# First stage of a two-layer decoder on eight cores: the mask row turned on chip, biases as rows, weights over two transfer queues, the key-value product moved ahead, ternary weights on VectorE

## The chip, the cores and the metric

The kernel runs on the eight cores of one Trainium2 chip. Each core computes one of eight sequences and exchanges nothing with the others; all weights are read by every core. The metric is device time in microseconds of the slowest core, as the median of several executions. Each core has TensorE (matrix products into PSUM), VectorE, ScalarE and GpSimd, and queues that issue transfers from memory: one on SyncE, one on ScalarE.

## What is computed

One sequence x of 128 tokens by 128 features and a context of 120 tokens pass through two layers of three blocks, each with a norm and a residual. What matters here is the first stage, linear attention and the cross attention behind it; in the second layer's last block the weights become ternary.

```python
def _L0_attn_ref(x, Wq, bq, Wk, bk, Wv, bv, Wo, bo):      # linear attention, 16 heads of 8
    kernel = lambda z: jax.nn.elu(z) + 1.0
    Q, K = kernel(x @ Wq.T + bq), kernel(x @ Wk.T + bk)
    V = x @ Wv.T + bv
    KV = jnp.einsum('bthd,bthe->bhde', K, V)
    Z = 1.0 / (jnp.einsum('bthd,bhd->bth', Q, K.sum(axis=1)) + 1e-06)
    out = jnp.einsum('bthd,bhde->bthe', Q, KV) * Z[..., None]
    return out @ Wo.T + bo
# cross attention, 16 heads of 64: q from x; k, v from the normed context and from x; softmax with a mask over the context
# last block: _ternary_linear, twice
    alpha = jnp.mean(jnp.abs(w))
    w_t = jnp.sign(w) * (jnp.abs(w) > 0.5 * alpha)
    w_q = w + jax.lax.stop_gradient(w_t - w)
x = x + _L0_attn_ref(_layernorm(x), ...)
x = x + _L0_xattn_ref(ctx, _layernorm(x), mask, ...)
x = x + _L0_ffn_ref(_layernorm(x), ...)                   # experts
x = x + _L1_attn_ref(_layernorm(x), ...)                  # retention
x = x + _L1_xattn_ref(ctx, _layernorm(x), ...)
x = x + _L1_ffn_ref(x, w_up, w_down)                      # ternary
```

## The kernel before

Each engine has a program of its own, written out by hand, and runs it strictly in the written order; semaphores are the only tie between engines (`pe.wait_ge(s["la_kf"], 1)` holds TensorE until VectorE has written k_f). So the order in an engine's program decides what stands behind a wait. Tokens or features lie on the 128 partitions, so nearly every tensor is one tile. PSUM is used as eight banks, `bank(i)`.

**Transfers** (the `block_.sync` function, from L302 on) are issued on SyncE's queue in this order: x (64 KB), context (60), `bias` (144; bias vectors repeated over 128 partitions), `lin` wk to wv (192), `lin` block to experts (144, with the output weight "wo" and the mask of heads "block"), the row "bo" (64), of `xat0` the pieces k, v, q (512 KB each), then the mask three times (once as a column `mask8`, twice as a row `mrow8`), xat0's "o", the remaining `rows`, `ffn`, and the weights of later blocks. ScalarE issues `con` (85.5 KB: identity and per-partition vectors).

**Linear attention.** VectorE takes the statistics of x, GpSimd the root (`root`, L1294), VectorE writes xn, TensorE turns it (`turn_h`), VectorE copies it as hT. Products with wk, wq and wv follow, each on top of a bias: `lay` puts a tile into PSUM by a product with the identity, `add_to` accumulates on it. VectorE and ScalarE apply elu+1 (k_f, q_f); k_f by v_1 gives the key-value matrix, VectorE masks it by heads into kv_b, two products by q_f give denominators and numerators, VectorE divides (o_T), and the product with "wo" (L343, on bank 0, where `lay` put x + bo, formed by GpSimd) ends the block. `context_keys(0)` and `context_keys(1)`, the products of the normed context c0T with the key weight k, stand among these in TensorE's program: the first ahead of k_f by v_1, the second behind it; `context_values(0)` stands ahead of the output product. Behind the output product VectorE turns the mask into 0 or -3e38 (`mrow`, `mcol`, L864 and L865), then takes the next statistics (L772).

**Cross attention** (`cross(a, stage)` in each engine's program; a=0 first layer, a=1 second). TensorE makes queries and keys of x for 16 heads (32 products of `xat_sb`), then values, then four units of four heads each: `guard` (a rough score whose maximum VectorE takes and negates), `scores`, `take_off` (the maximum is subtracted), exponentials on ScalarE, `sums` of the probabilities (GpSimd adds two tiles first, L1329), `weigh` (probabilities by values), inverses on ScalarE by Ln and Exp, `normalise` on VectorE, `project`. ScalarE has two other pieces between the exponentials of the units: `repeater()` (selector tiles for the experts, among them `sel`) after u=1 and `absolutes()` (absolute values of the `ffn` weights with their sums) after u=2.

**Ternary weights.** After the first cross attention TensorE sums the absolute values (`te_sum`), VectorE forms the thresholds, and GpSimd makes the ternary weights: five operations of 128 by 512 for "up" during the experts, five for "down" during retention (L1353 to L1361). Retention's rotations are products and adds on VectorE (L767, L764).

`keep_warm` issues products on a tile of ones whose result nobody reads.

## Time and profile before

| | |
|---|---|
| time before | 112.53 us, median of 3 runs (112.41 to 112.81) |
| the profiled execution's own time | 112.48 us |
| its span, first to last instruction, slowest core (core 4) | 110.9 us (all cores: 108.9 to 110.9) |
| busy on core 4 | TensorE 95.7 us (86%), VectorE 54.9, ScalarE 51.0, GpSimd 34.0 |
| granted TensorE clock, mean of the span | 0.951 to 0.998 of 2.4 GHz |
| transfers | 11.02 MB, nearly all in the first 42 us |

Busy TensorE here includes products that only keep it busy and products that wait in its pipeline, so 86% does not mean that TensorE sets the time. The profile's chain that ended last is of more use: it is followed back from the last instruction, at each step to what released it. By engine it is 56% TensorE, 13% VectorE, 9% issue (time in which an engine waited for nothing that the profile shows), 7% ScalarE, 7% transfers. In 40 equal slices of the span the granted clock shows 9 or more tenths but for the slices from 11 to 17 us (5 and 7) and around 22 to 25 us (5).

### The profile page before, as it was taken

How to read it: one execution, taken by the hardware profiler on the slowest of the kernel's cores; microseconds unless marked ns; L12 is line 12 of the kernel's file. 1: busy time of each engine (PE TensorE's matmuls, PEld its weight loads, DVE VectorE, ACT ScalarE, POOL GpSimd, SP SyncE). 2: the span in 40 equal slices, each digit the busy share in tenths (PEclk: the TensorE clock that was granted, in tenths of full speed). 3: DMA queues.
4: the chain of work that ended last, by engine and by line, in shares of the span. 5: the costliest groups of instructions: out<-in, count | busy, mean ns of one | idle time of the engine just before them, and what ended most of it. 6: DMA issues, size and time to landing. Idle time of an engine off the chain costs nothing.

```text
span 110.9 us, 2287 instructions; the slowest of 8 cores (108.9 to 110.9 us)
## 1 busy us (share of the span) xinstructions
PE 95.7 (86%) x725; PEld 71.3 (64%) x725; DVE 54.9 (49%) x169; ACT 51.0 (46%) x109; POOL 34.0 (31%) x38
## 2 busy tenths in 40 slices
PE   4962796399999989998999998995999998998990
PEld 1441772398768767865998974982954676574480
DVE  3483048206884711352678632695654397014332
ACT  1304095133448995167975100177930353554080
POOL 0211035200035060039998207983212100401000
PEclk9999579959999999999999999999999999999999
DMA  1899689999999710000000000000000000000000
GB/s 46 135 250 208 207 325 391 353 322 309 308 373 330 307 50 0 6 0 0 0 3 0 0 0 9 0 0 0 0 0 0 6 0 0 0 9 3 0 0 24
DMA packets 2878, 11.02 MB, mean 99 GB/s; under 512 B 442, under 2 KB 1458, under 8 KB 2226
## 3 DMA queue, kind: packets, MB, share of 16 engines
q1 hardware_dynamic: 2722, 10.79, 30.9%
q8 instruction: 6, 0.10, 0.3%
q10 hardware_dynamic: 144, 0.09, 0.3%
q14 instruction: 6, 0.05, 0.1%
HBM read 10.81 MB, written 0.07 MB: 98 GB/s over the span
## 4 chain that ended last, share of the span: by engine, by line
PE 56%; DVE 13%; issue 9%; ACT 7%; DMA 7%; SPq 2%; POOL 1%; POOLq 1%; DVEq 1%; ACTq 0%
PE psum L329 33%; DMA xat_sb<-xat 7%; PE psum L519 3%; PE psum L539 3%; PE psum L638 3%; DVE arena L764 2%; PE psum L548 2%; DVE nmax L885 2%; PE psum L501 2%; PE psum L487 2%; ACT ln_sum L1190 2%; PE psum L705 2%; DVE arena L767 1%; PE psum L349 1%; PE psum L490 1%
## 5 line engine op out<-in xcount | busy, mean ns | idle before, releaser
L329 PE MATMUL psum<-warm_b 128*128 128x512 bf16 (+1 forms) x70 | 18.6, 400 | 1.8 <-DVE warm_b L792 1.5
L329 PEld LDWEIGHTS psum<-warm_b 128*128 128x128 bf16 x70 | 7.0, 105 | 9.0 <-issue 4.6
L1329 POOL TENSOR_TENSOR p_s<-p_c,p_l 128x512 f32<-128x512 f32 x4 | 5.1, 1279 | 20.2 <-ACT p_l L1182 19.0
L1294 POOL TENSOR_TENSOR rstd<-ag,half_n 128x1 f32<-128x1 f32 x6 | 3.3, 552 | 21.6 <-DVE ag L777 17.4
L767 DVE TENSOR_TENSOR o_t<-psum,inverse 128x128 f32<-128x128 f32 x12 | 2.9, 286 | 12.8 <-ACT inverse L1194 12.8
L1103 ACT ACT_TABLE_LOAD x6 | 7.7, 1283 | 2.4 <-DVE v L806 2.3
L329 PE MATMUL psum<-hT,moe_sb 128*128 128x128 f32 (+1 forms) x68 | 8.4, 278 | 0.0
L329 PE MATMUL psum<-hT,xat_sb 128*128 128x128 f32 x48 | 7.5, 327 | 0.8 <-DVE hT L915 0.8
L329 PEld LDWEIGHTS psum<-hT,xat_sb 128*128 128x128 f32 x48 | 7.1, 239 | 1.4 <-issue 1.4
L329 PEld LDWEIGHTS psum<-hT,moe_sb 128*128 128x128 f32 (+1 forms) x68 | 7.8, 189 | 0.1
L885 DVE TENSOR_REDUCE nmax<-psum 128x4 f32<-128x992 f32 x6 | 7.1, 1186 | 0.5 <-PE psum L470 0.5
L1310 POOL TENSOR_TENSOR wv_lo<-xat_sb,wv_hi 128x512 fp32r<-128x512 f32 x3 | 3.8, 1271 | 10.7 <-ACT wv_hi L1129 10.7
L767 DVE TENSOR_TENSOR arena<-psum,rows_sb 128x512 f32<-128x512 f32 (+1 forms) x8 | 4.4, 554 | 3.5 <-PE psum L329 3.5
L1264 ACT ACTIVATE arena<-psum 64x512 f32<-64x512 f32 x2 | 1.2, 592 | 10.3 <-PE psum L329 10.2
L329 PEld LDWEIGHTS psum<-hT,ret_sb 128*128 128x128 f32 x48 | 5.4, 192 | 0.6 <-issue 0.6
L329 PE MATMUL psum<-hT,ret_sb 128*128 128x128 f32 x48 | 5.6, 276 | 0.1
L329 PE MATMUL psum<-c0T,xat_sb 128*128 128x120 f32 x16 | 3.6, 398 | 2.4 <-DMA xat_sb<-xat 2.4
L487 PE MATMUL psum<-aq,ak 64*120 64x128 f32 x48 | 5.2, 289 | 0.4 <-DVE nmax L885 0.4
L949 DVE SCALAR_TENSOR_TENSOR arena<-psum,con_sb,arena 128x128 f32<-128x128 f32 x16 | 4.7, 341 | 1.5 <-ACT arena L1243 1.5
L539 PE MATMUL psum<-p_c,v_c 120*64 120x128 f32 x48 | 5.0, 281 | 0.3 <-DVE o_t L767 0.3
L875 DVE CAST ak_r<-psum 128x512 fp32r<-128x512 f32 (+1 forms) x4 | 2.2, 558 | 6.0 <-PE psum L329 5.9
L487 PEld LDWEIGHTS psum<-aq,ak 64*120 64x120 f32 x48 | 3.6, 179 | 2.3 <-issue 2.3
(227 smaller groups left out, 212.3 us busy)
## 6 DMA issues: line engine op xcount, KB each, us to landing
xat_sb<-xat SPq DMA_DIRECT2D x4, 512.0 KB, 9.7
ret_sb<-ret SPq DMA_DIRECT2D x1, 2048.0 KB, 26.0
xat_sb<-xat SPq DMA_DIRECT2D x1, 1280.0 KB, 13.2
down_sb<-down SPq DMA_DIRECT2D x1, 1152.0 KB, 20.8
moe_sb<-moe SPq DMA_DIRECT2D x1, 1104.0 KB, 15.2
moe_sb<-moe SPq DMA_DIRECT2D x1, 1024.0 KB, 17.5
rows_sb<-rows SPq DMA_DIRECT2D x1, 632.0 KB, 11.7
ffn_sb<-ffn SPq DMA_DIRECT2D x1, 512.0 KB, 12.0
```

What stands on the lines that cost most here:

```text
L329: return mm(out, w, m, start=True, stop=True)
L487: mm(bank(b + h, rows=slice(0, S2))[:, i * S:(i + 1) * S], ak[half, p, 0:S2], aq[half, p, :], start=(i == 0), stop=False, skip_group_check ...
L519: last = mm(bank(7, 2 * S)[half, :], ones_f[0:rows_, 0:HD], p[0:rows_, 2 * h * S:2 * (h + 1) * S], start=(i == 0), stop=(i == len(parts) - 1),
L539: last = mm(weighed_in(a, u, i)[half, :], v[a][:, 4 * u + 2 * i + h, :], p[u % 2][0:rows_, at:at + S], start=((i == 0 or u == units - 1) a ...
L638: mm(bank(7, D), hw[:, j, i * S:(i + 1) * S], part(down, DOWN, "wd", (4 * j + i) * D, D), start=False, stop=False, skip_group_check=True)
L767: return V.tensor_tensor(out, a, b, ALU.mult)
L885: V.tensor_reduce(out, src, AX_X, ALU.max, negate=True).then_inc(s["at_max"], 1)
L949: V.scalar_tensor_tensor(out=out, in0=up, scalar=b, in1=g, op0=ALU.add, op1=ALU.mult)\
L1103: A(warm[:, at:at + 1], ones_f[0:1, 0:1], func)
L1294: P.tensor_tensor(rstd[:, 0:1], ag[:, 1:2], half_n[:], ALU.pow).then_inc(s["ln_rstd"], 1)
L1310: P.tensor_tensor(wv_lo[:, at], part(tile, table, "v", i * BANK, BANK), wv_hi[:, at].bitcast(F32), ALU.subtract).then_inc(s["wv_lo"], 1)
L1329: P.tensor_tensor(p_s[:], p_c[u % 2][:], p_l[u % 2][:], ALU.add).then_inc(s["at_added"], 1)
```

## The change

- Biases come as one row of one partition; `lay_bias` puts them into PSUM by a product of a row of ones with the row. The output bias is laid on top of x in PSUM (`lay(bank(0, D), x[:])`, then `lay_bias`), and GpSimd's addition x + bo is gone, as is its transfer.
- The mask comes as a row twice; the column load is gone. GpSimd turns the rows (two one-row operations behind the context's root), TensorE turns the row into a column by a product with a single one, ScalarE copies it to `mcol` between the two context gains.
- ScalarE's queue issues `lin` wk to wv and `xat0` k, behind `con`. SyncE's issues x, context, the bias row, the mask rows, `lin` block to experts, v, q, o and on as before.
- On TensorE the key-value product comes ahead of all products with context weights; `context_keys(0)` waits for the mask column and k and stands ahead of the output product, `context_keys(1)`, `context_values(0)` behind it, `context_values(1)` behind the turn of the next norm.
- VectorE writes `mrow`, p_c and ak_r constants ahead of xn, and the context statistics behind xn.
- In the first cross attention the sums of the last unit go to bank 1; `repeater()` goes behind the last inverse, `absolutes()` behind the first exponentials; the sum of absolute values is a product inside `weigh` of the second unit.
- Ternary weights are made on VectorE by three operations each (`ternary`): "up" and the first of "down" inside the first cross attention, the remaining two of "down" among the experts. GpSimd's ten operations are gone.

```diff
-            load(bias[:], bias_d, "bias_in")
-            piece(lin, lin_d, LIN, "wk", "wv", "lin_in")
+            load(bias[:], bias_d, "bias_in")
+            for at in (0, HD):
+                load(mrow8[at:at + 1, :], mask_d, "mask_in")
             piece(lin, lin_d, LIN, "block", "experts", "block_in")
-            piece(rows, rows_d, ROWS, "bo", "bo", "bo_in")
-            piece(xat0, xat0_d, XAT0, "k", "k", "k0_in")
             piece(xat0, xat0_d, XAT0, "v", "v", "v0_in")
             piece(xat0, xat0_d, XAT0, "q", "q", "q0_in")
-            load(mask8[:], mask_d, "mask_in")
...
+            def lay_bias(out, name, start=True):
+                return mm(out, ones_f[0:1, :], part(bias, BIAS, name), start=start, stop=False, skip_group_check=True)
...
-            lay(bank(2, D), part(bias, BIAS, "bk"))
+            lay_bias(bank(2, D), "bk")
+            lay_bias(bank(7, D), "bv")
...
-            pe.wait_ge(s["bias_ok"], 1)
-            lay(bank(0, D), resb[0][:])
+            keep_warm(BANK + 2 * S, 6)
-            pe.wait_ge(s["k0_in"], 16)
-            pe.wait_ge(s["cx_gain"], 1)
-            context_keys(0)
             pe.wait_ge(s["la_vf"], 1)
             pe.wait_ge(s["la_kf"], 1)
             one(bank(3, D + 1), k_f[:], v_1[:]).then_inc(s["la_kvsum"], 1)
-            context_keys(1)
+            lay(bank(0, D), x[:])
+            lay_bias(bank(0, D), "bo", start=False)
+            pe.wait_ge(s["mask_row"], 2)
+            one(bank(5, 1, slice(0, S2)), mrow[0:1, :], ones_b[0:1, 0:1]).then_inc(s["mask_col"], 1)
...
             pe.wait_ge(s["cx_gain"], 1)
-            pe.wait_ge(s["v0_in"], 16)
-            context_values(0, 7)
+            pe.wait_ge(s["mask_ok"], 1)
+            pe.wait_ge(s["k0_in"], 16)
+            context_keys(0)
             pe.wait_ge(s["block_in"], 16)
             pe.wait_ge(s["la_o"], 2)
             add_to(bank(0, D), o_T[:], part(lin, LIN, "wo")).then_inc(s["la_out"], 1)
+            context_keys(1)
+            pe.wait_ge(s["v0_in"], 16)
+            context_values(0, 7)
+            turn_h(XATT0, 3)
+            pe.wait_ge(s["cx_gain"], 2)
+            context_values(1, 4)
...
+                    if n == 1:
+                        pe.wait_ge(s["te_abs"], 2)
+                        one(bank(6, 2 * S + 2)[:, 2 * S:], ones_f[:], wabs[:])
...
-            context_values(1, 4)
-            keep_warm(BANK, 2)
-            turn_h(XATT0, 3)
...
             statistics(x[:]).then_inc(s["ln_var"], 1)
-            dve.wait_ge(s["ctx_in"], 16)
...
+            V.memset(mrow[:], 0.0).then_inc(s["mask_zero"], 1)
+            for i in range(2):
+                V.memset(p_c[i][96:128, :], 0.0).then_inc(s["at_zero"], 1)
+            V.tensor_copy(ak_r[:, :, KEYS:], wide(ones_f[:, 0:PADDED - KEYS], PAIRS[0]))
...
-            for at in (0, HD):
-                V.tensor_scalar(mrow[at:at + 1, :], mrow8[at:at + 1, :], -MASKED, MASKED, ALU.mult, ALU.add)
-            V.tensor_scalar(mcol[:], mask8[:], -MASKED, MASKED, ALU.mult, ALU.add).then_inc(s["mask_ok"], 1)
+            def ternary(i, name, steps):
+                w = part(ffn, FFN, name)
+                for step in steps:
+                    if step == 0:
+                        dve.wait_ge(s["te_thr"], 1)
+                        V.scalar_tensor_tensor(out=t_gt[i][:], in0=w, scalar=thr[:, i:i + 1], in1=w, op0=ALU.is_gt,
+                                               op1=ALU.subtract).then_inc(s["te_above"], 1)
+                    if step == 1:
+                        dve.wait_ge(s["te_above"], i + 1)
+                        V.scalar_tensor_tensor(out=t_lt[:], in0=w, scalar=thr_n[:, i:i + 1], in1=t_gt[i][:], op0=ALU.is_lt,
+                                               op1=ALU.subtract).then_inc(s["te_below"], 1)
+                    if step == 2:
+                        dve.wait_ge(s["te_below"], i + 1)
+                        V.tensor_tensor(w, w, t_lt[:], ALU.subtract).then_inc(s["te_all" if i else "te_up"], 1)
...
-                for u in range(units - 2, units):
-                    normalise(u)
+                if a == 0:
+                    ternary(0, "up", range(3))
+                normalise(units - 2)
+                if a == 0:
+                    ternary(1, "down", (0,))
+                normalise(units - 1)
...
             weighted(3)
+            dve.wait_ge(s["te_up"], 1)
+            ternary(1, "down", (1, 2))
             dve.wait_ge(s["mo_out"], 1)
...
             act.dma_start(con[:], con_d).then_inc(s["con_in"], 16)
+            for tile, src, (lo, hi), done in ((lin, lin_d, (LIN["wk"][0], sum(LIN["wv"])), "lin_in"),
+                                              (xat0, xat0_d, (XAT0["k"][0], sum(XAT0["k"])), "k0_in")):
+                act.dma_start(tile[:, lo:hi], src[:, lo:hi]).then_inc(s[done], 16)
...
-                    if a == 0 and u == 1:
-                        repeater()
-                    if a == 0 and u == 2:
+                    if a == 0 and u == 0:
                         absolutes()
                 inverses(units - 1)
+                if a == 0:
+                    repeater()
...
-            pool.wait_ge(s["bo_in"], 16)
-            biased(0, "bo")
+            pool.wait_ge(s["mask_in"], 32)
+            pool.wait_ge(s["mask_zero"], 1)
+            pool.wait_ge(s["cx_rstd"], 1)
+            for i, at in enumerate((0, HD)):
+                P.tensor_scalar(mrow[at:at + 1, :], mrow8[at:at + 1, :], -MASKED, MASKED, ALU.mult, ALU.add)\
+                    .then_inc(s["mask_row"], 1)
+                pool.wait_ge(s["mask_row"], i + 1)
+            root(XATT0)
             low_v(xat0, XAT0, 1)
-            root(XATT0)
...
-            ternary(0, "up")
             root(RETENTION)
             pool.wait_ge(s["ln_norm"], RETENTION)
             biased(3, "gnb")
-            ternary(1, "down")
```

## Rows read from the trace of the kernel before

**Rows 1.** Cores: span and mean granted TensorE clock, slowest and fastest core.
```profile
core 1: 108.9 us, clock 0.998
...
core 4: 110.9 us, clock 0.968
```
**Rows 2.** Chain that ended last, core 4, by time: start, length, what.
```profile
3.85 7.62 DMA xat_sb<-xat
...
11.72 3.83 PE psum L329 x18
...
17.13 0.72 DVE mrow L864
...
18.51 0.21 DVE st L772
```
**Rows 3.** Timeline, core 4, 3 to 18 us: start, length, engine, instruction, idle before.
```profile
3.81 0.20 DVE L777 BATCH_NORM_AGGREGATE ag<-st 128x2 f32<-128x9 f32 x1
...
6.46 1.03 DVE L828 MEMSET p_c<- 32x512 f32 x2 [0.16 <-issue]
...
7.19 0.46 PE L343 MATMUL psum<-lin_sb,hT 128*128 128x128 f32 x2 [0.87 <-DMA lin_sb<-lin]
...
9.00 0.29 DVE L841 SCALAR_TENSOR_TENSOR k_f<-psum,k_n 128x128 f32<-128x128 f32 x1
...
13.54 0.65 PE L329 MATMUL psum<-v,k_f 128*128 128x129 f32 x2
...
17.32 0.46 PE L343 MATMUL psum<-lin_sb,o_T 128*128 128x128 f32 x2 [0.47 <-DVE o_T L767]
```
**Rows 4.** Timeline of TensorE: queries and keys on core 4, then core 1.
```profile
21.38 5.44 PE L329 MATMUL psum<-hT,xat_sb 128*128 128x128 f32 x32 [0.77 <-DVE hT L915]
...
20.93 3.81 PE L329 MATMUL psum<-hT,xat_sb 128*128 128x128 f32 x32 [0.77 <-DVE hT L915]
```
**Rows 5.** Windows, core 4: stretch, busy PE, PEld, DVE, ACT, POOL, clock, DMA, GB/s.
```profile
20.90:24.80 3.90, 3.42 (x18) 3.45 (x19) 0.23 (x1) 1.40 (x3) 0.46 (x1) 0.62 0.97 321
```
**Rows 6.** Timeline, core 2: context keys, masked key sums, output product.
```profile
10.84 1.12 PE L329 MATMUL psum<-c0T,xat_sb 128*128 128x120 f32 x8 [1.82 <-DMA xat_sb<-xat]
...
12.30 0.29 DVE L848 TENSOR_SCALAR kv_b<-lin_sb,psum 128x128 f32<-128x128 f32 x1 [2.27 <-PE psum L329]
...
14.86 0.46 PE L343 MATMUL psum<-lin_sb,o_T 128*128 128x128 f32 x2 [0.47 <-DVE o_T L767]
```
**Rows 7.** Transfers, us to landing: k, v, q of core 4; k, core 5; ffn, core 4.
```profile
xat_sb<-xat SPq DMA_DIRECT2D x1, 512.0 KB, 7.6
...
xat_sb<-xat SPq DMA_DIRECT2D x1, 512.0 KB, 9.3
...
xat_sb<-xat SPq DMA_DIRECT2D x1, 512.0 KB, 10.2
...
xat_sb<-xat SPq DMA_DIRECT2D x1, 512.0 KB, 6.0
...
ffn_sb<-ffn SPq DMA_DIRECT2D x1, 512.0 KB, 12.0
```
**Rows 8.** Timeline, core 4: selector copy; VectorE after an idle stretch, twice.
```profile
35.78 1.89 ACT L1150 ACTIVATE sel<-lin_sb 96x2048 bf16<-96x2048 f32 x1
...
43.06 0.49 DVE L767 TENSOR_TENSOR o_t<-psum,inverse 128x128 f32<-128x128 f32 x2 [2.89 <-ACT inverse L1194]
...
65.91 0.30 DVE L772 BATCH_NORM_STATS2 st<-psum 128x6 f32<-128x128 f32 x1 [1.86 <-PE psum L667]
```
**Rows 9.** Timeline, core 4, retention; last, one form's durations min, median, max in ns.
```profile
74.60 1.27 POOL L1361 TENSOR_TENSOR ffn_sb<-ffn_sb,t_gt 128x512 f32<-128x512 f32 x1
...
74.63 1.79 DVE L764 TENSOR_TENSOR arena<-arena 128x512 f32<-128x512 f32 x1
...
75.34 0.59 ACT L1265 ACTIVATE arena<-psum 64x512 f32<-64x512 f32 x1
...
L767 DVE TENSOR_TENSOR diag<-con_sb,nmax x6: 691/692/694, 28.8 to 93.1; 128x512 fp32r<-128x512 f32 x6
```

More of the change, by code:

```diff
@@ L163, in build_program @@
         res = [sb(f"res{i}", [S, D]) for i in range(5)]
-        resb = {i: sb(f"resb{i}", [S, D]) for i in range(4)}
+        resb = {i: sb(f"resb{i}", [S, D]) for i in range(1, 4)}
         gk = sb("gk", [128, 3])
@@ L228, in build_program @@
         wabs, thr, thr_n = sb("wabs", [128, 2]), sb("thr", [128, 2]), sb("thr_n", [128, 2])
-        t_gt, t_lt = sb("t_gt", [128, DFF]), sb("t_lt", [128, DFF])
+        t_gt, t_lt = [sb(f"t_gt{i}", [128, DFF]) for i in range(2)], sb("t_lt", [128, DFF])
         t_abs = t_lt
@@ L376, in _ @@
             add_to(bank(1, S), part(lin, LIN, "wq"), hT[:]).then_inc(s["la_q"], 1)
-            lay(bank(7, D), part(bias, BIAS, "bv"))
             add_to(bank(7, D), hT[:], part(lin, LIN, "wv")).then_inc(s["la_v"], 1)
@@ L380, in _ @@
             tr(bank(4, S2), cn[:], ident[0:S2, 0:S2]).then_inc(s["cx_turned"], 1)
-            pe.wait_ge(s["bias_ok"], 1)
-            lay(bank(0, D), resb[0][:])
+            keep_warm(BANK + 2 * S, 6)
             halves = [slice(HD * h, HD * h + HD) for h in range(2)]
-            def context_keys(g):
-                for i in range(4):
-                    last = one(bank(5 + g)[:, i * S2:(i + 1) * S2], part(xat0, XAT0, "k", (4 * g + i) * 128, 128), c0T[:])
-                last.then_inc(s["cx_k0"], 1)
-            pe.wait_ge(s["k0_in"], 16)
-            pe.wait_ge(s["cx_gain"], 1)
-            context_keys(0)
             pe.wait_ge(s["la_vf"], 1)
@@ L408, in _, with context_keys @@
             one(bank(2, S), kv_b[:, 0:D], q_f[:]).then_inc(s["la_num"], 1)
+            def context_keys(g):
+                for i in range(4):
+                    last = one(bank(5 + g)[:, i * S2:(i + 1) * S2], part(xat0, XAT0, "k", (4 * g + i) * 128, 128), c0T[:])
+                last.then_inc(s["cx_k0"], 1)
             def context_values(i, b):
@@ L592, in _ @@
             one(bank(5, rows=slice(0, S2)), c1T[:], part(xat1, XAT1, "v")).then_inc(s["cx_v1"], 1)
-            lay(bank(6, E), part(bias, BIAS, "br"))
+            lay_bias(bank(6, E), "br")
             keep_warm(4 * BANK, 7)
@@ L829, in _ @@
             V.tensor_copy(ak_r[:, :, KEYS:], wide(ones_f[:, 0:PADDED - KEYS], PAIRS[0]))
+            dve.wait_ge(s["ln_rstd"], LINEAR + 1)
+            V.tensor_scalar(xn[:], x[:], ag[:, 0:1], rstd[:, 0:1], ALU.subtract, ALU.mult).then_inc(s["ln_norm"], 1)
+            dve.wait_ge(s["ctx_in"], 16)
+            link(V.bn_stats(cst[:], cx[:]))
+            link(V.bn_aggr(cag[:], cst[:]))
+            V.tensor_scalar(crstd[:, 0:1], cag[:, 1:2], EPS, None, ALU.add).then_inc(s["cx_var"], 1)
+            dve.wait_ge(s["ln_turned"], 1)
+            V.tensor_copy(hT[:], bank(0, S)).then_inc(s["h_ok"], 1)
+            dve.wait_ge(s["con_in"], 16)
+            for a in range(2):
+                V.tensor_scalar(gk[:, a:a + 1], vec(f"g_l{a}"), (1 + EPS) ** -0.5, None, ALU.mult)
+            V.tensor_scalar(gk[:, 2:3], vec("bq"), 1.0, None, ALU.add)
             dve.wait_ge(s["cx_rstd"], 1)
@@ L1134, in high_h @@
                 A(h_hi, hT[:], ACT.Copy).then_inc(s["h_hi"], 1)
-            context_keys(0)
+            for g in range(2):
+                context_keys(g)
             act.wait_ge(s["v0_in"], 16)
             high_v(xat0, XAT0)
-            context_keys(1)
             for i, b in enumerate((7, 4)):
@@ L1296, in biased @@
             def biased(i, name):
-                P.tensor_tensor(resb[i][:], res[i - 1][:] if i else x[:], row(name), ALU.add).then_inc(s["bias_ok"], 1)
+                P.tensor_tensor(resb[i][:], res[i - 1][:], row(name), ALU.add).then_inc(s["bias_ok"], 1)
             def low_h(n):
@@ L1429, in _layout @@
                     block=const["block"], experts=const["experts"]),
[L1430 to L1431 removed]
+        "bias": np.concatenate([a[k] for k in ("L0_attn_bk", "L0_attn_bv", "L0_ffn_br", "L0_attn_bo")])[None, :],
+        "rows": pack(ROWS, NROWS, bd_s=repeated(a["L0_ffn_bd_s"]), g_o0=repeated(a["L0_xattn_g_o"]),
                      b_o0=repeated(a["L0_xattn_b_o"]),
```

90 lines of the change are left out of this document (30 added, 60 removed).

## Prediction, made before the changed kernel was run

> **What bounds the kernel now.** I read the cores first: the spans run from 108.9 us on core 1 to 110.9 on core 4 [rows 1]. The time is that of the slowest core, so core 4 is the one to follow; its profiled execution took 112.48 us, 1.58 more than its span and 0.05 under the median of 112.53. Sums below are made against 112.48.
>
> Then the chain of waits of core 4. From 3.85 on it is one transfer for 7.62 us, then 3.83 us of TensorE at L329, and it comes to LayerNorm statistics only at 18.51 [rows 2]. The transfer is the key weight of the first cross attention ("k", 512 KB), for `context_keys(0)`. The timeline shows who queues behind it: k_f is written at 9.00 to 9.29, but the product k_f by v_1 starts at 13.54 [rows 3]. It needs nothing of that weight; TensorE's order puts it behind `context_keys(0)`. From 17.13 the chain is `mrow` (two one-row operations and one column): VectorE does the mask while the finished linear attention waits for its statistics [rows 2].
>
> Last, the queries and keys of the stage: 32 products in 5.44 us on core 4, 3.81 on core 1 [rows 4]. The granted clock explains it: over 20.9 to 24.8 it was 0.62 on core 4 [rows 5], a mixture of 1.2 and 2.4 GHz, while core 1 has 0.998 over its whole span [rows 1], 2.4 GHz; core 4's TensorE had been nearly idle just before. Core 4 ends this work at 26.82, core 1 at 24.74: 2.08 apart, as the spans are 2.0 apart. So everything after it costs every core the same, 84.1 us, and the forecast needs two things: when the slowest core ends its queries and keys, and what changes later.
>
> **Part 1: up to the linear attention.** The x branch loses its wait for the context, but three writes that stood after hT (`mrow`, p_c, ak_r) now stand ahead of xn. The two p_c memsets alone took 1.03 from 6.46 on [rows 3]; with the other two writes I count 1.6 us. The mean is known at 4.01 [rows 3]; the root on GpSimd takes about half of that time anyway, so xn starts near 5.6, some 0.8 later than before, and behind it VectorE has three context operations (0.8 us) before it can copy hT: hT at 6.95, first product at 7.1. Before, it started at 7.19, because it waited for `lin` [rows 3]. Here `lin` comes second on ScalarE's queue, issued about 1 us earlier. Net: nothing, 0.3 either way. Were the memsets not covered by the old `lin` wait, they would cost 0.85.
>
> k_f then stands at 9.2, as before. The product follows at once and kv_b at 9.8. On core 2, where TensorE blocked least, kv_b starts at 12.30 and the output product at 14.86 [rows 6]: 2.56 us. Between them TensorE now also lays x, the output bias and the mask column, some 1.0 us of small work of which I put 0.15 on the path. Output product: 12.5 at the earliest, against 17.32 [rows 3].
>
> **The waits that come with it.** GpSimd waits for the two mask rows, short transfers that move from behind q to ahead of `block`, then turns them by two one-row operations; queued behind them are the root of the next norm, not asked for before 13, and the low halves of the value weights, not before the values at 20. TensorE waits for these rows after the product, with the two products by q_f queued behind; on VectorE such a row took 0.2 to 1.0, so two end near 8.5 to 9.5, ahead of 10. ScalarE waits for the mask column with the second context gain and the key copies behind it, 0.3 at most. The two transfer issues on ScalarE (0.9 us) go ahead of a table load that is not needed before 8. I cost all of these at nothing; if the mask rows came late, each microsecond past 10 would be one on the path.
>
> **Part 2: the key weight moves in front of the output product.** `context_keys(0)` still waits for k and still stands ahead of the output product in TensorE's order. So that starts at the later of 12.5 and k's landing plus 1.2 (its eight products took 1.12 on core 2 [rows 6]). Landing is the unknown. Before, k landed at 3.9 + 7.6 = 11.5 on core 4, at 9.9 on core 5; v at 4.3 + 9.3 = 13.6 on core 4, q at 4.8 + 10.2 = 15.0 [rows 7]. Bounds: 9.9 (best k) and 13.6 (today's v). By bytes (sizes in the section on the kernel before): k had 1,265 KB issued up to and with it, v 1,777. Now k ends beside v in the other queue when 1,569 KB have moved (bias tiles and bo gone): 0.6 of the way from 11.5 to 13.6, 12.7. It is issued near 2.0 instead of 3.85 and ahead of v, so I take 12.2. The output product: 13.4.
>
> The Trainium skill, page "DMA: Bandwidth & Descriptors", section "Issuing engines are not separate DMA queues", speaks against this part: transfers issued by different engines run on the same 16 DMA engines and interleave, so a second issuer saves issue time only. By that rule k would land with v, and that is a rival below; no row of before shows two large transfers on two queues.
>
> **Part 3: from the output product to the queries.** Before: 17.32 to 21.38, 4.06 us. The mask (three VectorE operations) now lies on GpSimd and ScalarE, which takes off about 0.6: the output product ended at 17.78 [rows 3], and the chain has the statistics from 18.51 on [rows 2]. Behind the output product TensorE now has `context_keys(1)` (1.1), v's wait, one context value product (1.0), the turn, another (1.0): the last ends 0.2 after hT is ready. So 3.75: queries at 17.15. v must land by 14.9 and q by 17.1; both did before, and 208 KB less stands ahead of them. If v came later, each microsecond would be one on the path.
>
> **Part 4: clock.** TensorE is now busy nearly without a gap from k's landing to the queries, where core 4 idled. I take 3.81: queries and keys end at 20.96 instead of 26.82, **5.86 us earlier**. Bounds: 20.1 (k hidden), 24.0 (k at 13.6, low clock).
>
> **Part 5: inside the cross attention.** The selector copy (1.89 us [rows 8]) leaves the space between exponentials and goes behind the last inverse, where the context keys of the next layer are the first to ask for ScalarE, 2.5 us later. The absolute values move ahead of the second exponentials and delay them by about 0.5 (estimate); the chain does not feel it, since TensorE is busy with scores then. TensorE gains a two-column product (0.2). VectorE gets two threshold operations and four of 512 columns near 0.69: three (2.2 us with their waits) where it stands idle for 2.89 us ahead of the third unit's products at 43.06 [rows 8], one before the last unit's. Without that cover the three would cost 2.2. Net gain 0.1; bounds 0.4 lost, 0.4 won.
>
> **Part 6: ternary weights off GpSimd.** The remaining two operations (1.4 us) go into VectorE's idle 1.86 us ahead of the statistics at 65.91 [rows 8]; if that cover were gone they would cost 1.4. The gain is elsewhere. In retention GpSimd's last ternary step runs 74.60 to 75.87, and VectorE's add of two SBUF tiles, started at 74.63, takes 1.79 [rows 9]. The same size with two SBUF inputs takes 0.69 where nothing contends [rows 9]; 1.79 is 1.24 of waiting and 0.55. It ends at 76.42; ScalarE, which takes it next, is free at 75.93 [rows 9], so 0.5 is sure. An earlier add of the same form, also beside a ternary step, holds up ScalarE's previous pair as well; with both gone I count **0.9**, bounds 0.5 and 1.1.
>
> The Trainium skill, page "SBUF — State Buffer", section "SBUF: two separate sides", calls this port pair an exclusive lock: whoever starts second waits. The row agrees (the add ends 0.55 after GpSimd's step). The rule also cuts the other way: were VectorE's new operations to meet GpSimd's sum of probabilities in part 5, one would wait up to 1.28.
>
> **Sum:** 112.48 - 5.86 - 0.1 - 0.9 = 105.6; with the median 0.05 higher, **105.7**.
>
> **Rivals.** (a) *The second queue is no second way*: k lands at 13.6 with v, the output product at 14.8, queries end at 22.4: 107.1. For it: v is asked for at nearly the same time, and by bytes the two together need until then. Against: k is issued 1.85 us earlier. (b) *The clock falls on one core of eight*, as it did for 5.44 against 3.81: plus 1.6, 107.3. For it: the slowest counts, and most cores showed a low stretch in the first 26 us. Against: the idle stretches that went before are filled. (c) *k is early* (11.2 or less): the output product at 12.5, queries end at 20.1, 104.8; with the larger gain of part 6, 104.4. (d) *The change does not do what it says*: v or q land late enough to hold the queries until 20, and they end at 23.8 to 25.4 by the clock: 108.5 to 110.1. Against: q stood at 15.0. (e) *Slower*: the absolute values wait for `ffn`, and ScalarE now has them ahead of the second exponentials, so a late `ffn` stops the whole attention. It landed at 10.0 + 12.0 = 22.0 [rows 7]; the new place asks for it near 27. Each microsecond beyond is one lost; from 34.2 on the kernel is slower than before, and at 36 it takes 114.7. Against: no queue gets more bytes ahead of it.
>
> **How the numbers follow.** Forecast 0.52, (a) 0.15, (b) 0.17, (c) 0.10, (d) 0.03, (e) 0.03. The range 104.2 to 107.8 takes in the forecast, (a), (b) and (c), and leaves out (d), (e) and (a) together with (b). About 0.3% is what a measurement can tell from no change; only (e) is slower, and between (d) and (e) lies the little that is no change: faster 0.95, within 0.02, slower 0.03.
>
> **What would show it.** Right: kv_b starts before 10.3 on all cores; the output product starts within 1.4 us of k's landing, or at 12.5; no `mrow` on VectorE; queries in 3.8 to 4.3 us; both retention adds below 0.8. Wrong: the output product waits for k beyond 13.5 (a); the granted clock falls below 0.7 in a stretch that holds queries or context products on the slowest core (b); TensorE waits for v or q (d); ScalarE waits for `ffn` (e). If the time falls under 104, another saving than these was missed, most likely in the cross attention.

## The result, and the profile after it

The changed kernel takes 106.97 us (median of four runs, 106.52 to 107.23), 0.9495 of the time before, with a 95% interval of 0.9429 to 0.9561. The prediction was 105.7, its range 104.2 to 107.8: the sign and the range held, the middle was 1.3 us short. Medians are over all executions, while the ratios leave out slow ones (one die's cores at a lower clock, or over 1.5% above the fastest of the same kernel), so a ratio can differ from that of the medians. The profiled execution took 107.12. Its cores, first the fastest, then the slowest (before: [rows 1]):

```profile
core 2: 103.2 us, clock 0.993
...
core 3: 105.6 us, clock 1.000
```

The chain that ended last, core 3, start of it (start, length, what; before: [rows 2]):

```profile
1.07 2.48 DMA x_sb<-x
...
12.88 2.12 PE psum L328 x10
...
15.44 2.78 PE psum L328 x10
18.33 4.59 PE psum L328 x34
```

The transfer of 7.62 us and the mask are gone from it. What stands there now is TensorE, almost without a break. The timeline of core 3 over the same stretch (start, length, engine, instruction, idle before; before: [rows 3, 4]):

```profile
3.64 0.29 DVE L774 BATCH_NORM_STATS2 st<-x_sb 128x6 f32<-128x128 f32 x1 [1.37 <-DMA x_sb<-x]
...
9.77 0.29 DVE L841 SCALAR_TENSOR_TENSOR k_f<-psum,k_n 128x128 f32<-128x128 f32 x1
10.23 0.77 PE L328 MATMUL psum<-v,k_f 128*128 128x129 f32 x2
...
13.10 1.90 PE L328 MATMUL psum<-c0T,xat_sb 128*128 128x120 f32 x8
14.79 0.65 PE L346 MATMUL psum<-lin_sb,o_T 128*128 128x128 f32 x2
...
19.11 3.81 PE L328 MATMUL psum<-hT,xat_sb 128*128 128x128 f32 x32
```

And the same on core 2, where no stretch is slow (before: [rows 6]):

```profile
10.78 0.29 DVE L848 TENSOR_SCALAR kv_b<-lin_sb,psum 128x128 f32<-128x128 f32 x1 [1.34 <-DMA lin_sb<-lin]
...
11.75 1.12 PE L328 MATMUL psum<-c0T,xat_sb 128*128 128x120 f32 x8
13.22 0.46 PE L346 MATMUL psum<-lin_sb,o_T 128*128 128x128 f32 x2 [0.35 <-DVE o_T L769]
...
16.76 3.81 PE L328 MATMUL psum<-hT,xat_sb 128*128 128x128 f32 x32
```

Three things are to be seen. The key-value product follows k_f at once, at 10.23 instead of 13.54. Eight context key products take 1.12 us on core 2 and 1.90 on core 3. Core 5 takes the same 1.90 for them, and its granted clock reads 0.50 from 11 to 15 us, which is 1.2 GHz; that core 3 ran at 1.2 GHz too is read from its durations (its six groups from the key-value product to the output product take the times of core 5, within 0.01), since its own clock row reads 1.00 (see the last section). Core 3 ends its queries and keys at 22.92, core 2 at 20.57. Of these 2.35 us, 0.43 is x, which lands later on core 3: VectorE begins x's statistics at 3.64 there and at 3.21 on core 2. And core 2 waits 1.34 us for `block`, which nobody waited for before. No core waits for k. The transfers of core 2, issue to landing (before: [rows 7]); k is issued at 1.99, `block` at 2.87:

```profile
xat_sb<-xat ACTq DMA_DIRECT2D x1, 512.0 KB, 7.6
lin_sb<-lin ACTq DMA_DIRECT2D x1, 192.0 KB, 4.1
lin_sb<-lin SPq DMA_DIRECT2D x1, 144.0 KB, 7.7
```

Retention on core 3 (before: [rows 9]): both adds of two SBUF tiles take 0.69, with no GpSimd work beside them.

```profile
64.34 0.29 DVE L1023 COPY hT<-psum 128x128 f32<-128x128 f32 x1 [0.55 <-PE psum L358]
67.70 0.69 DVE L766 TENSOR_TENSOR arena<-arena 128x512 f32<-128x512 f32 x1
70.38 0.69 DVE L766 TENSOR_TENSOR arena<-arena 128x512 f32<-128x512 f32 x1
...
73.01 1.09 ACT L1298 ACTIVATE r_v<-psum 128x512 f32<-128x512 f32 x2
```

### The profile page after: what moved, and what is told of

Read it like the earlier page. It is cut to its first block, busy times and chain, and to the rows that moved or that the text cites. A ratio compares the mean times of both kernels' runs of the same rounds, so it can differ in the third digit from the quotient of the medians.

```text
span 105.6 us, 2282 instructions; the slowest of 8 cores (103.2 to 105.6 us)
## 1 busy us (share of the span) xinstructions
PE 97.6 (92%) x729; PEld 72.6 (69%) x729; DVE 56.9 (54%) x172; ACT 51.1 (48%) x110; POOL 19.9 (19%) x29
## 4 chain that ended last, share of the span: by engine, by line
PE 76%; DVE 8%; issue 5%; ACT 4%; DMA 2%; POOLq 1%; DVEq 0%; ACTq 0%
PE psum L328 41%; PE psum L547 5%; PE psum L506 3%; PE psum L492 3%; PE psum L640 3%; PE psum L556 3%; PE psum L346 3%; PE psum L524 3%; DMA x_sb<-x 2%; DVE nmax L897 2%; PE psum L495 2%; PE psum L342 2%; PE psum L707 2%; PE psum L352 1%; PE psum L358 1%
## 5 line engine op out<-in xcount | busy, mean ns | idle before, releaser
L328 PE MATMUL psum<-warm_b 128*128 128x512 bf16 (+1 forms) x71 | 19.4, 408 | 1.7 <-DVE warm_b L794 1.5
L328 PEld LDWEIGHTS psum<-hT,xat_sb 128*128 128x128 f32 x48 | 5.5, 192 | 1.2 <-issue 1.2
L328 PE MATMUL psum<-hT,xat_sb 128*128 128x128 f32 x48 | 5.8, 278 | 0.0
L1273 ACT ACTIVATE arena<-psum,con_sb 128x128 f32<-128x128 f32 x16 | 4.5, 362 | 1.2 <-PE psum L328 1.2
L495 PE MATMUL psum<-aq,ak 64*128 64x128 f32 x48 | 4.8, 272 | 0.0
## 6 DMA issues: line engine op xcount, KB each, us to landing
xat_sb<-xat SPq DMA_DIRECT2D x1, 1280.0 KB, 13.6
```

The source lines that it names most:

```text
L328: return mm(out, w, m, start=True, stop=True)
L495: mm(bank(b + h)[:, (2 + i) * S:(3 + i) * S], ak[half, p, S2:KEYS], aq[half, p, :], start=False, stop=False, skip_group_check=True)
L1273: A(si[:, j, i * S:(i + 1) * S], bank(1 + j % 2)[:, i * S:(i + 1) * S], ACT.Silu, bias=vec("bg", 4 * j + i)).then_inc(s["mo_silu"], 1)
```

## The experiments

The theory after this reading: the gain comes from the product no longer standing behind k (as forecast), and what is missing was lost because TensorE runs at 1.2 GHz up to about 17 us on the slowest core ("theory C"). Its rivals were that k's landing still sets the stage, that the late `block` does, and that the late x does. Every ratio below is to the kernel before on the same chip; the changed kernel has 0.9495 (0.9429 to 0.9561).

**One queue.** Both weights of ScalarE's queue go back to SP's.

```diff
+            piece(lin, lin_d, LIN, "wk", "wv", "lin_in")
             piece(lin, lin_d, LIN, "block", "experts", "block_in")
+            piece(xat0, xat0_d, XAT0, "k", "k", "k0_in")
...
-                act.dma_start(tile[:, lo:hi], src[:, lo:hi]).then_inc(s[done], 16)
```

> The changed kernel with the two weights of ScalarE's queue (wk to wv, and k) put back into SP's queue, in the old order; the rest is as changed. Theory L (k's landing sets the output product, as in the prediction): k lands near 11.5 to 11.8, 2 us later than its 8.6 to 9.9 in the changed kernel, and the time rises by the same: about 108.5 to 109. Theory C (on the slowest core TensorE is the bound from 6.2 us on, at 1.2 GHz until about 17 us; k has room): keys(0) starts at 13.1 on that core, so k at 11.8 is still early; block lands near 7.5 to 8.5 instead of 10 to 10.8, the wait of 0.5 to 1.3 us for it ahead of kv_b is gone on cores 1, 2 and 4, and the time is 106.7 to 107.3.

Measured: 106.56 us, 0.9498 (0.9429 to 0.9566), the time of the changed kernel. k now lands 4.4 to 7.9 us after its issue near 3.8 to 4.0, so between 8.2 and 11.7; core 3, x and `block` on it:

```profile
3.38 0.29 DVE L776 BATCH_NORM_STATS2 st<-x_sb 128x6 f32<-128x128 f32 x1 [1.12 <-DMA x_sb<-x]
...
12.08 1.90 PE L330 MATMUL psum<-c0T,xat_sb 128*128 128x120 f32 x8
```

```profile
lin_sb<-lin SPq DMA_DIRECT2D x1, 144.0 KB, 3.3
```

`block` comes 3.3 us after its issue instead of 7.0 on core 3 with two queues, its wait is gone, and no keys are held up by k. As a mean of the cores k landed only 0.8 us earlier with two queues (9.2 instead of 10.0), and `block` 3.7 us later. x itself, the first transfer on SP's queue in either kernel, can come later too: in the eight traces with a second queue the last core begins x's statistics at 3.86 to 4.54, in the five with one queue at 3.36 to 3.69. So the second queue moved landings about and was worth nothing. The Trainium skill, page "DMA: Bandwidth & Descriptors", section "Issuing engines are not separate DMA queues", says that transfers run on the same 16 DMA engines and interleave, whichever engine started them. The traces agree in that what k gained, `block` and x lost. Theory L, that of the prediction, falls.

**`block` on ScalarE's queue,** between lin and k.

```diff
-            piece(lin, lin_d, LIN, "block", "experts", "block_in")
...
+                                              (lin, lin_d, (LIN["block"][0], sum(LIN["experts"])), "block_in"),
```

> The changed kernel with the piece block to experts issued on ScalarE's queue between lin and k, instead of on SP's. Theory B (the late block is what was missed): the time falls by the wait, 0.5 to 1.3 us, to 105.7 to 106.5. Theory C (TensorE at 1.2 GHz is the bound on the slowest core): kv_b stops waiting for block on every core and starts near 9.6 to 10.3 on cores 1, 2 and 4, but the slowest core had no such wait; 106.7 to 107.1. k lands later by about 0.4 and is still not waited for.

Measured: 108.0 us, 0.9598 (0.948 to 0.9717). Both expectations missed, though the interval overlaps that of the changed kernel, so a loss of time is not shown. kv_b waits for no transfer any more, but k lands 11.0 us after its issue on core 5, and now it is waited for on cores 0, 2 and 5 (core 5 here):

```profile
13.63 2.03 PE L327 MATMUL psum<-c0T,xat_sb 128*128 128x120 f32 x8 [0.73 <-DMA xat_sb<-xat]
```

So the rule of the prediction (the later of the two inputs) holds, and k's slack is what the changed kernel has in hand: it lands between 8.6 and 9.9 and is asked for between 11.6 and 13.3.

**More warm-up products,** and **none** (three groups taken out).

```diff
-            keep_warm(BANK + 2 * S, 6)
+            keep_warm(3 * BANK, 6)
             turn_h(LINEAR, 0)
...
-            keep_warm(BANK + 2 * S, 6)
+            keep_warm(2 * BANK + 2 * S, 6)
```

> The changed kernel with 768 columns of warm-up products more ahead of the first turn and 512 more ahead of the key-value product. Theory C (low clock between 6.5 and 17 us): if the added products keep TensorE at 2.4 GHz, context keys take 1.1 instead of 1.9 on all cores, the queries start at 16.8 to 17.3 on all, and the time is 104.9 to 105.6; if the clock falls all the same, the added products stand in the way: 107.0 to 107.6. Theory X (the late landing of x on the slow cores is what they lose): no change or slower by 0.3, clock up or not.

> The changed kernel without the three groups of warm-up products between the first stretch of TensorE and the key-value product (ahead of the first turn, ahead of the first projection, behind the context's turn). Theory C: every core falls to 1.2 GHz near 5 to 7 us, the fast cores join the slow ones (queries start at 18.5 to 19.5 on all, against 16.8 to 19.1), and the slowest is little changed or up to 0.7 later, as it was at 1.2 GHz already: 106.8 to 107.7, with the spans of the cores closer together. Theory X (the clock has no part in the loss): removing products from a TensorE that is busy makes the time 0.3 to 0.8 shorter, 106.2 to 106.7.

Measured with more: 0.9391 (0.9279 to 0.9503), 106.59 us; the profiled execution took 105.14. There all eight cores run their keys in 1.12 (core 6 is slow up to 10.6 us, no other past 6.5); queries start at 15.7 to 17.2. Core 3 with more, then core 3 with none:

```profile
10.73 1.12 PE L328 MATMUL psum<-c0T,xat_sb 128*128 128x120 f32 x8
...
15.73 3.81 PE L328 MATMUL psum<-hT,xat_sb 128*128 128x128 f32 x32
```

```profile
13.97 1.90 PE L328 MATMUL psum<-c0T,xat_sb 128*128 128x120 f32 x8
...
19.39 3.81 PE L328 MATMUL psum<-hT,xat_sb 128*128 128x128 f32 x32
```

With none: 107.32 us, 0.9539 (0.9488 to 0.9591); keys(0) take 1.90 on all eight cores, and the spans lie between 104.0 and 105.9 (changed kernel: 103.2 to 105.6). The durations are as theory C has it: with work added ahead of them the same products take 1.12 on every core, with work taken away 1.90. In time the fuller kernel can't be told from the changed one by this run alone (the intervals overlap; its four executions are 105.14, 106.0, 107.18 and 107.57, and single cores in them still came in at 104.5 to 106.0); the last experiment settles that. Theory X, the late x, falls as the main cause. A part of it stays: 0.43 us on core 3 of the changed kernel, and in the run with none core 3, the slowest, begins x's statistics at 4.54, other cores from 3.15 on.

**TensorE's order alone,** in the kernel before.

```diff
-            pe.wait_ge(s["k0_in"], 16)
-            pe.wait_ge(s["cx_gain"], 1)
-            context_keys(0)
...
             one(bank(3, D + 1), k_f[:], v_1[:]).then_inc(s["la_kvsum"], 1)
-            context_keys(1)
...
+            pe.wait_ge(s["k0_in"], 16)
+            context_keys(0)
             pe.wait_ge(s["block_in"], 16)
             pe.wait_ge(s["la_o"], 2)
             add_to(bank(0, D), o_T[:], part(lin, LIN, "wo")).then_inc(s["la_out"], 1)
+            context_keys(1)
```

> The kernel before with one part of the change alone, TensorE's order: the key-value product, the two products by q_f, context keys(0), the output product, context keys(1), context value 0, in this order. Mask, transfers, bias tiles and ternary weights stay as before. Theory O (the order carries nearly all of the gain): the output product starts at k's landing (9.9 to 11.6 in the kernel before) plus 1.2 to 1.9, near 13 to 14 instead of 17.3; the queries start near 18 to 19.5 and take 3.8; time = 107.0 + 0.9 (retention) + 0.5 (last sums) + 0.6 (mask) = 109.0, range 108.3 to 109.8. Theory Q (order without the second queue and the smaller bias tiles is held up by k): the output product near 15, time above 110.

Measured: 112.85 us, 1.006 (1.0014 to 1.0106). Theory O missed altogether, and Q as well, since the output product starts at 12.5 to 14.6, as O had it. The timeline of core 5 shows what took the place of the wait:

```profile
13.30 0.65 PE L343 MATMUL psum<-lin_sb,o_T 128*128 128x128 f32 x2
15.30 2.49 POOL L1307 TENSOR_TENSOR wv_lo<-xat_sb,wv_hi 128x512 fp32r<-128x512 f32 x2 [6.92 <-ACT wv_hi L1126]
16.07 1.80 DVE L861 TENSOR_SCALAR mrow<-mrow 1x120 bf16<-1x120 uint8 x2 [3.12 <-DMA mrow<-mask]
...
17.95 0.29 DVE L769 BATCH_NORM_STATS2 st<-psum 128x6 f32<-128x128 f32 x1
...
20.91 5.44 PE L329 MATMUL psum<-hT,xat_sb 128*128 128x128 f32 x32 [0.78 <-DVE hT L912]
```

The output product is 4 us earlier than in [rows 3], and VectorE then waits 3.12 us for the mask's transfer, whose place is behind q; its two one-row operations fall beside GpSimd's two low halves and take 1.80; the statistics come at 17.95, half a microsecond ahead of [rows 2]; and behind the idle stretch the queries take 5.44. (The edit leaves the turn of the next norm and the second context value product where they were, so it is not the whole of the changed kernel's order.) On cores 0, 1 and 6 the mask lands in time, and another wait stands in its place, of 2.6 to 3.0 us: xn, the normalised input of the next stage, needs the root, which GpSimd takes only behind the two low halves (`wv_lo`, what is left of the value weights after ScalarE's rounded `wv_hi`). Core 1:

```profile
17.68 0.34 DVE L785 TENSOR_SCALAR xn<-res,ag,rstd 128x128 f32<-128x128 f32 x1 [2.97 <-POOL rstd L1291]
```

**Order, mask transfers behind `block`, and GpSimd's root ahead of the low halves,** in the kernel before; and **the root alone put back** in the changed kernel.

```diff
             piece(lin, lin_d, LIN, "block", "experts", "block_in")
+            load(mask8[:], mask_d, "mask_in")
...
-            low_v(xat0, XAT0, 1)
             root(XATT0)
+            low_v(xat0, XAT0, 1)
```

> The kernel before with TensorE's order of the earlier run, and two small moves beside it: the three mask transfers stand right behind block on SP's queue (the mask itself stays three operations on VectorE), and GpSimd takes the root of the next norm ahead of the low halves of the value weights. Theory J (the order alone gained nothing because the mask rows landed at 15.1 and the root stood behind 2.5 us of GpSimd work; parts that only pay together): mask operations at o_T's end near 13.5, statistics near 14.5, queries from 17.5 to 18.5 on the slowest core in 3.8 to 4.5 us, end near 22 to 23; with 84.1 us behind that and 1.6 around the span 107.7 to 108.9. Rival: something else of the change (bias rows, second queue) carries the gain, and this stays above 110.5.

> The changed kernel with one line moved back: on GpSimd the root of the next norm stands behind the low halves of the value weights again. Theory J: ScalarE hands over the high halves only near 16 to 19 us, behind the copies of the context keys, and GpSimd then works 2.5 us, so the root comes at 19 to 22 instead of 15 to 16.5; the queries start 3 to 5 us later, after an idle TensorE, which may add up to 2.6 at 1.2 GHz: 110 to 113.5. Rival (the place of the root is without weight, as the prediction had it at nothing): 106.8 to 107.3.

The first: 110.34 us, 0.9821 (0.9737 to 0.9905), a gain, but less than J expected. The mask now costs nothing, and the root follows the statistics; but the output bias, a transfer behind the mask's, holds up TensorE ahead of the product on the slowest cores (core 5; then its xn, which falls beside GpSimd's low halves, started at 17.61):

```profile
10.51 0.53 POOL L1295 TENSOR_TENSOR resb<-x_sb,rows_sb 128x128 f32<-128x128 f32 x1 [3.47 <-DMA rows_sb<-rows]
11.18 0.76 PE L339 MATMUL psum<-resb,con_sb 128*128 128x128 f32 x2 [0.84 <-POOL resb L1295]
...
17.75 1.21 DVE L785 TENSOR_SCALAR xn<-res,ag,rstd 128x128 f32<-128x128 f32 x1 [0.80 <-POOL rstd L1291]
```

The changed kernel lays the bias from its own row and has no such wait. Two more things keep this run above the changed kernel: xn takes 1.21 instead of 0.35 beside the low halves on seven of eight cores, and on core 1 xn is ready near 16.5 but turned only at 18.83, behind context value products that the changed kernel puts behind the turn. What each of the three costs was not measured apart. The second: 114.13 us, 1.0126 (1.0063 to 1.019), above even J's range, and slower than the kernel before. One line moved costs 7.2 us. Core 3, timeline and one window (busy times, then clock, DMA share, GB/s):

```profile
19.17 2.48 POOL L1340 TENSOR_TENSOR wv_lo<-xat_sb,wv_hi 128x512 fp32r<-128x512 f32 x2 [9.33 <-ACT wv_hi L1159]
21.62 0.53 POOL L1324 TENSOR_TENSOR rstd<-ag,half_n 128x1 f32<-128x1 f32 x1
22.26 0.35 DVE L790 TENSOR_SCALAR xn<-res,ag,rstd 128x128 f32<-128x128 f32 x1 [5.86 <-POOL rstd L1324]
...
24.70 5.21 PE L328 MATMUL psum<-hT,xat_sb 128*128 128x128 f32 x32
```

```profile
23.00:27.00 4.00, 4.00 (x14) 2.90 (x14) 0.41 (x1) 1.08 (x3) 0.45 (x1) 0.50 0.97 338
```

The root waits in GpSimd's order for high halves that ScalarE hands over only behind the context key copies; TensorE idles 4.4 us and its queries run at 1.2 GHz.

**The mask back on VectorE,** its rows and column loaded ahead of `block`.

```diff
+            load(mask8[:], mask_d.rearrange("o k -> k o"), "mask_in")
...
-            one(bank(5, 1, slice(0, S2)), mrow[0:1, :], ones_b[0:1, 0:1]).then_inc(s["mask_col"], 1)
...
+            for at in (0, HD):
+                V.tensor_scalar(mrow[at:at + 1, :], mrow8[at:at + 1, :], -MASKED, MASKED, ALU.mult, ALU.add)
+            V.tensor_scalar(mcol[:], mask8[:], -MASKED, MASKED, ALU.mult, ALU.add).then_inc(s["mask_ok"], 1)
```

> The changed kernel with the mask back on VectorE, two rows and a column behind o_T; GpSimd's two operations, TensorE's mask column and ScalarE's copy of it are gone, and context keys(0) does not wait for the mask. Theory M (prediction): the three operations (0.7 us) stand between o_T and the statistics, of which the output product covers 0.6 at full clock and up to 1.2 at 1.2 GHz; so between 0.6 later on fast cores and 0.2 earlier on slow ones (TensorE loses the column, 0.2): 106.8 to 107.4. Rival: the mask's 0.6 us is lost in full on the slowest core: 107.5 to 107.8.

Measured: 107.85 us, 0.9618 (0.9529 to 0.9707), which the interval can't part from the changed kernel. On core 7, the slowest, the three operations stand in the shadow of the output product:

```profile
14.60 0.44 DVE L865 TENSOR_SCALAR mrow<-mrow 1x120 bf16<-1x120 uint8 x2
...
15.16 0.65 PE L348 MATMUL psum<-lin_sb,o_T 128*128 128x128 f32 x2
15.91 0.30 DVE L775 BATCH_NORM_STATS2 st<-psum 128x6 f32<-128x128 f32 x1 [0.70 <-PE psum L348]
```

So where its rows have landed and GpSimd is idle beside it, the mask on VectorE adds nothing ahead of the statistics on this core; what it cost before went with its late landing and with GpSimd beside it. (On cores 1, 2 and 5 kv_b now waits 1.3 to 2.1 us for `block`, which stands behind one transfer more; that this is the 0.9 us of the median was not tried.)

**The ternary steps back on GpSimd,** five operations for each weight, where they were.

```diff
-                    ternary(0, "up", range(3))
...
+            ternary(0, "up")
             root(RETENTION)
             pool.wait_ge(s["ln_norm"], RETENTION)
             biased(3, "gnb")
+            ternary(1, "down")
```

> The changed kernel with the ternary steps of both weights back on GpSimd (five operations each, the first weight behind the context keys of the second layer, the second ahead of the value weights); thresholds, absolute values and selector copy stay where the change put them. Theory P (the prediction's price, GpSimd and VectorE in each other's way in retention): both adds of 128x512 go from 0.69 back to 1.7 to 1.8, and the time from the projections of retention to its values is 0.9 longer: 107.7 to 108.0. Rival: the steps on VectorE cost as much in the cross attention as they save here: 106.7 to 107.2.

Measured: 108.43 us, 0.9656 (0.9577 to 0.9735). On core 2 of it:

```profile
64.41 0.29 DVE L1017 COPY hT<-psum 128x128 f32<-128x128 f32 x1 [0.55 <-PE psum L358]
67.77 1.75 DVE L766 TENSOR_TENSOR arena<-arena 128x512 f32<-128x512 f32 x1
70.82 1.79 DVE L766 TENSOR_TENSOR arena<-arena 128x512 f32<-128x512 f32 x1
...
74.00 1.08 ACT L1292 ACTIVATE r_v<-psum 128x512 f32<-128x512 f32 x2
```

From hT to the values 9.59 us, against 8.67 in the changed kernel: 0.92, the price of theory P. The median rose by 1.46. Of the rest, 0.36 is a longer gap behind the second attention, between GpSimd's root of the mean square and VectorE's use of it (98.45 to 98.91 here, 97.43 to 97.53 on core 3 of the changed kernel); why it is longer stays open. The Trainium skill, page "SBUF — State Buffer", section "SBUF: two separate sides", calls the port pair that VectorE and GpSimd share an exclusive lock. The traces agree: besides these adds (1.79), a mask row pair takes 1.80 beside GpSimd's low halves and 0.44 alone, an xn 1.21 and 0.35, and each ends 0.1 to 0.6 us behind the GpSimd step beside it.

**The last unit's sums back in bank 7.**

```diff
-            return bank(1 if u == UNITS[a] - 1 else 7, 2 * S)
+            return bank(7, 2 * S)
...
-                    if 0 < u < units - 1:
+                    if n:
```

> The changed kernel with the sums of each attention's last unit back in bank 7, behind the logarithm of the unit before. Theory S (the prediction left this edit out of the second attention): in the second attention the last sums start 0.4 later and wait for ln_sum again; the time from its last exponentials to the statistics goes from 5.0 to 5.5 us, and the whole is 0.4 to 0.6 longer, or up to 1.0 if the first attention loses as well: 107.3 to 107.9. Rival: the 0.5 us between the exponentials of the second attention and its statistics came from elsewhere: 106.8 to 107.1, with no such wait.

Measured: 107.21 us, 0.9552 (0.9494 to 0.9609), not to be told from the changed kernel. In the second attention the time from the last exponentials to the statistics was 5.49 before, is 5.02 in the changed kernel and 5.19 here:

```profile
95.54 0.59 ACT L1182 ACTIVATE p_l<-psum 128x512 f32<-128x512 f32 x1
...
101.03 0.30 DVE L1073 BATCH_NORM_STATS2 st<-psum 128x6 f32<-128x128 f32 x1 [0.74 <-PE psum L548]
```

```profile
90.71 0.59 ACT L1212 ACTIVATE p_l<-psum 128x512 f32<-128x512 f32 x1
...
95.73 0.30 DVE L1093 BATCH_NORM_STATS2 st<-psum 128x6 f32<-128x128 f32 x1 [0.80 <-PE psum L556]
```

The wait for the logarithm came back (0.38 ahead of the sums), but only 0.17 of the 0.47 reached the end. Where the other 0.3 of the gain comes from stays open.

**A better version:** one queue, and warm-up products of 2048 and 1536 columns at the two places.

```diff
-            keep_warm(BANK + 2 * S, 6)
+            keep_warm(4 * BANK, 6)
             turn_h(LINEAR, 0)
...
-            keep_warm(BANK + 2 * S, 6)
+            keep_warm(3 * BANK, 6)
```

> Two edits that did not hurt alone, put together on the changed kernel: both weights back on SP's queue (block lands early), and more warm-up products, 2048 columns ahead of the first turn and 1536 ahead of the key-value product. Theory C: with block early and TensorE at 2.4 GHz on all cores the queries start at 15.7 to 16.7 everywhere: 104.2 to 105.4. If single cores still fall to 1.2 GHz: a median of 105.5 to 106.8. Rival (no use of the clock): 106.8 to 107.5.

Measured: 105.23 us (six runs, 104.26 to 107.17), 0.9304 (0.9251 to 0.9358), below the changed kernel's interval. It differs from the one-queue run (0.9429 to 0.9566) only in its warm-up products, and the two intervals don't meet: so the filling of TensorE's gaps is shown in time too. In its profiled execution every core runs its keys in 1.12, queries start at 15.8 to 16.3, and the spans lie within 0.4 us:

```profile
core 2: 102.7 us, clock 1.000
...
core 4: 102.3 us, clock 1.000
```

## Why the prediction held, and where it missed

Made against the profiled execution the sum was 105.6, and 107.12 came: 1.52 more. It splits by the prediction's own steps.

**Part 2 failed.** It had k land at 12.2, bounds 9.9 to 13.6, and set the output product by it. k landed between 8.6 and 9.9, at or under the lower bound, and nothing waited for it; v came 3.2 to 4.0 us behind it on every core. The step that failed is the reckoning by bytes, which took k to share evenly with v from issue on; what really came late in the shared transfers was `block` (6.9 to 7.7 us after its issue), which the step did not follow. Of rival (a) the heading holds, since a single queue gives the same time, but not its mechanism: k landed far ahead of v, and not with it at 13.6. Rival (c) had its condition come true (k at 11.2 or less), and its sum then ends the queries and keys at 20.1; core 2 came near it with 20.57, the slowest core ended 2.82 us later. That the total lies so near the forecast is in part luck: with the early k the output product was due at 12.5 and not at 13.4, and these 0.9 us hid as much of what follows.

**Parts 1 and 4, the clock.** On core 3 hT came at 7.02 (forecast 6.95), but four products that lay biases stand behind the turn in TensorE's program, which the prediction put at nothing; they took 1.22 (0.71 on core 2), and with a warm-up product they held the first projection to 7.89 instead of 7.1. k_f was put at 9.2 and came at 9.77 on core 3 (8.54 on core 2), the laid work of 0.15 became 0.7 ahead of the denominator (kv_b's first part ends at 11.40, the product by q_f starts at 12.08), keys took 1.90 instead of 1.1, and the output product stood at 14.79 instead of 13.4. It then took 4.32 to the queries, against 3.75 (core 2: 3.54). The step that failed is "TensorE is now busy nearly without a gap from k's landing to the queries", taken as a reason for the full clock there: core 3 was busy and still took the times of the lower one. Part 4's own number, 3.81 for queries and keys, came out on all eight cores. Together the slowest core ended them at 22.92 instead of 20.96: 1.96 lost, which is rival (b) in its effect (its 1.6 us) but 10 us earlier in the stage, in the context keys and not in the queries. The runs with more and with fewer warm-up products show this cause in the durations, the better version against the one-queue run in time. Two signs that the prediction named for being right missed with it: kv_b starts at 10.10 to 11.35, before 10.3 on one core only, and the output product at 13.2 to 15.0, neither at 12.5 nor within 1.4 of k's landing.

**Part 3 had the right sum for the wrong reason.** The mask was priced at 0.6 us of VectorE, and the root of the norm, moved ahead of the low halves, got no price at all. The order alone gained nothing (1.006), and the root put back cost 7.2 us. So the gain of 5.9 us that Part 4 booked on the product's place is a joint gain: the order without the other two moves met another wait at the same 18 us, and the whole change without the root's move gave all of it back. The trace of before had it: `mrow` takes 1.21 from 17.13 on beside GpSimd's low halves (15.54 to 18.04), and the prediction read it as work of its own.

**Part 5** was put at 0.1 gained; the stretch from the end of queries and keys to the statistics of the output norm took 19.54 on core 3 and 19.58 before on core 4: near enough in sum; its single terms were not measured apart. **Part 6** was put at 0.9 and measured 0.92, in the trace and again when undone. **Left out** was the second attention, where the sums' new bank holds as well: its end got 0.47 shorter, of which undoing the bank gave back only 0.17. With 1.96, 0.06 less in Part 5, 0.02 and 0.47 the other way, that makes 1.53 against the 1.52 measured. Rivals (d) and (e) did not come up; two of the prediction's figures for rivals are slips (by its own terms (e) is slower from 33.8 on, not 34.2, and (c) with the larger Part 6 gives 104.6, not 104.4), and nothing hangs on them.

## What to carry over

When a wait goes, list everything that the next step reads, with its own queue and its place there: here the product's early start paid only since the mask's transfer and GpSimd's root moved with it. Take the clock of the stretch that you compress from its own rows on every core, and fill short idle gaps ahead of it before you count on the full one. Moving one transfer to another issuer's queue moves others back; ask which of them is read first (here x and `block` moved back, and both are read early).

## What the runs showed of the hardware

The clock of a window row seems to miss a low clock at times; that is read from durations, as follows. Both lines are windows (busy times of PE, PEld, DVE, ACT, POOL, then clock, DMA share, GB/s), the first of core 3, the second of core 5 of the changed kernel:

```profile
13.00:15.00 2.00, 2.00 (x11) 2.00 (x11) 1.26 (x4) 0.00 (x0) 0.00 (x0) 1.00 1.04 389
```

```profile
9.00:16.00 7.00, 6.30 (x28) 5.98 (x29) 3.29 (x13) 2.14 (x7) 0.80 (x3) 0.51 0.98 285
```

On both cores eight key products take 1.90 us there, 1.7 times the 1.12 of core 2, yet core 3's clock reads 1.00. The duration of a known group of products was the sign that fitted the ends of the stage on both cores. And the same idle time did not do the same on two cores: TensorE stood idle 0.72 us ahead of the key-value product on core 5 and 0.71 on core 2, both with projections at 0.39 just before; core 5 ran that product in 0.77 and stayed slow up to 16 us, core 2 ran it in 0.46 and stayed fast. What parts the two cores stays open; warm-up products lowered the time in the median, and single cores still came in slow.
